# Splitting the last layer's columns 384 and 128, with the safety flag summed in one cell

### What is the reference?

```python
def reference(x, ctx, W0, a_self0, a_neigh0, b0, W1, a_self1, a_neigh1, b1, w_gating, w_linear):
    # x (4, 512, 512), ctx (4, 512, 128); two graph attention layers of 8 heads x 64
    adj = layernorm(x)
    h = gat_layer(ctx, adj, W0, a_self0, a_neigh0, b0)
    x = x + gat_layer(h, adj, W1, a_self1, a_neigh1, b1)
    # feed-forward in fp8 (e4m3): 512 -> 2 x 2048 -> 512
    y = layernorm(x)
    gate = gelu(qdot(y, w_gating[0]))
    return x + qdot(gate * qdot(y, w_gating[1]), w_linear)

def gat_layer(x, adj, W, a_self, a_neigh, b):
    feat = einsum('nf,hfo->hno', x, W)
    e = leaky_relu(self_term[:, :, None] + neigh_term[:, None, :], 0.2)
    e = e + -1e10 * (1.0 - adj)[None]
    return elu(concat_heads(softmax(e) @ feat + b))
```

### What was edited?

The last layer's columns are split 384 and 128 instead of 256 and 256, with the weight pieces cut to match: four of 4 blocks by 384 columns, then 8, 6 and 2 blocks by 128 columns. VectorE tests the first five for large values, and ScalarE sums the squares of the last two (before: of the last one). VectorE combines its tests ahead of the last two additions into a cell `bad` per partition, 0 or 1e30, and TensorE adds `bad` and the two late sums of squares over all partitions in one PSUM cell; a single comparison with the allowed maximum makes the flag. Each engine's announcement of the final branch moves from the program's head to a place behind its first work.

```diff
-HALF = D // 2
-WL_PARTS = [(0, 8, 0), (8, 8, 0), (0, 4, HALF), (4, 4, HALF), (8, 4, HALF), (12, 2, HALF), (14, 2, HALF)]
+COLUMNS = [(0, 384), (384, D)]
+WL_PARTS = [(0, 4, 0), (4, 4, 0), (8, 4, 0), (12, 4, 0), (0, 8, 1), (8, 6, 1), (14, 2, 1)]
...
+SQUARES_MAX = 0.99 * FP8_MAX ** 2
+BAD = 1e30
...
-        w8_linear = sb("w8_linear", [P, 2, HB, HALF], FP8)
+        w8_linear = [sb(f"w8_linear{c}", [P, HB, c1 - c0], FP8) for c, (c0, c1) in enumerate(COLUMNS)]
...
-        LATE = 1
+        LATE = 2
...
             sp.dma_start(W1[:, :, :], T["W1"]).then_inc(W1_loaded, 16)
-            for i, (t, c0) in enumerate(Y_PARTS):
+            announce(sp)
+            for i, (t, c0, c1) in enumerate(Y_PARTS):
                 sp.wait_ge(out_ready, i + 1)
-                sp.dma_start(T["out"][t * P:(t + 1) * P, c0:c0 + HALF], out_t[:, t, c0:c0 + HALF]).then_inc(stored, 16)
+                sp.dma_start(T["out"][t * P:(t + 1) * P, c0:c1], out_t[:, t, c0:c1]).then_inc(stored, 16)
...
-            pe.wait_ge(ok_ready, 1)
-            pe.matmul(ok_ps[0:1, 0:1], ok_min[:, 0:1], ones[:, 0:1], start=True, stop=True).then_inc(ok_summed, 1)
+            pe.wait_ge(bad_ready, 1)
+            pe.matmul(ok_ps[0:1, 0:1], bad[:, 0:1], ones[:, 0:1], start=True, stop=False)
+            for i in range(LATE):
+                pe.wait_ge(squared, PAIRS // 2 + i + 1)
+                mm = pe.matmul(ok_ps[0:1, 0:1], late_sumsq[:, i:i + 1], ones[:, 0:1], start=False, stop=(i == LATE - 1))
+            mm.then_inc(bad_summed, 1)
...
             see(f"g{PAIRS - 1}")
-            see("l0")
-            see("l1")
+            for i in range(4):
+                see(f"l{i}")
             halve_seen(256)
             add_rows(0)
             add_rows(1)
-            see("l2")
-            see("l3")
             see("l4")
-            halve_seen(128)
-            see("l5")
-            step(V.tensor_reduce(big[:, :], seen[:, 0:128], AX.X, ALU.max))
-            V.tensor_scalar(ok[:, NT:NT + 1], big[:, :], 1.0, None, ALU.is_lt)
+            step(V.tensor_reduce(big[:, :], seen[:, 0:256], AX.X, ALU.max))
+            mark(V.tensor_scalar(ok[:, NT:NT + 1], big[:, :], 1.0, None, ALU.is_lt))
+            dve.wait_ge(squared, PAIRS // 2)
+            step(V.tensor_scalar(ok[:, NT + 1:], sumsq[:, :], SQUARES_MAX, None, ALU.is_lt))
+            step(V.tensor_reduce(ok_min[:, :], ok[:, :], AX.X, ALU.min))
+            V.tensor_scalar(bad[:, :], ok_min[:, :], -BAD, BAD, ALU.mult, ALU.add).then_inc(bad_ready, 1)
             add_rows(2)
             add_rows(3)
-            dve.wait_ge(squared, PAIRS // 2 + LATE)
-            step(V.tensor_scalar(ok[:, NT + 1:], sumsq[:, :], 0.99 * FP8_MAX ** 2, None, ALU.is_lt))
-            V.tensor_reduce(ok_min[:, :], ok[:, :], AX.X, ALU.min).then_inc(ok_ready, 1)
-            dve.wait_ge(ok_summed, 1)
-            V.tensor_scalar(bad_flag[0:1, 0:1], ok_ps[0:1, 0:1], P - 0.5, None, ALU.is_lt).then_inc(flag_ready, 1)
+            dve.wait_ge(bad_summed, 1)
+            V.tensor_scalar(bad_flag[0:1, 0:1], ok_ps[0:1, 0:1], SQUARES_MAX, 0.5, ALU.is_lt, ALU.is_lt).then_inc(flag_ready, 1)
...
-        hints = [(engine, engine.mark_branch_hint_location()) for engine in engines]
-        fast_program(nc, T, S, sem, bad_flag, flag_ready, stored)
+        hints = []
+
+        def announce(engine):
+
+            hints.append((engine, engine.mark_branch_hint_location()))
+
+        fast_program(nc, T, S, sem, bad_flag, flag_ready, stored, announce)
```

More of the change, by code:

```diff
@@ L48, with fast_program @@
 FAST_STORES = 4
-def fast_program(nc, T, S, sem, bad_flag, flag_ready, stored):
+SQUARES_MAX = 0.99 * FP8_MAX ** 2
+BAD = 1e30
+def fast_program(nc, T, S, sem, bad_flag, flag_ready, stored, announce):
     with ExitStack() as st:
@@ L108, in fast_program @@
         rms = sb("rms", [P, NT])
-        sumsq = sb("sumsq", [P, PAIRS // 2 + LATE])
+        sumsq = sb("sumsq", [P, PAIRS // 2])
+        late_sumsq = sb("late_sumsq", [P, LATE])
+        bad = sb("bad", [P, 1])
         peak = sb("peak", [P, 3])
@@ L117, in fast_program @@
         big = sb("big", [P, 1])
-        ok = sb("ok", [P, NT + 1 + PAIRS // 2 + LATE])
+        ok = sb("ok", [P, NT + 1 + PAIRS // 2])
         ok_min = sb("ok_min", [P, 1])
@@ L133, in fast_program @@
         peak_all_ps = bank[0][:, P:P + 3]
-        Y_PARTS = [(t, c0) for c0 in (0, HALF) for t in range(OT)]
-        y_ps = [bank[i][:, 0:HALF] for i in (1, 2, 7, 0)]
+        Y_PARTS = [(t, c0, c1) for c0, c1 in COLUMNS for t in range(OT)]
+        y_ps = [bank[i][:, 0:c1 - c0] for i, (_, c0, c1) in zip((1, 2, 7, 0), Y_PARTS)]
         ok_ps = bank[5]
@@ L188, in fast_program @@
         out_ready = sem("out_ready")
-        ok_ready = sem("ok_ready")
-        ok_summed = sem("ok_summed")
+        bad_ready = sem("bad_ready")
+        bad_summed = sem("bad_summed")
         def weights(piece):
@@ L196, in weights @@
                 return w8_gating[:, i, :], wg_loaded[i]
-            k, n, c0 = WL_PARTS[i]
-            return w8_linear[:, c0 // HALF, k:k + n, :].rearrange("p k d -> p (k d)"), wl_loaded[i]
+            k, n, c = WL_PARTS[i]
+            return w8_linear[c][:, k:k + n, :].rearrange("p k d -> p (k d)"), wl_loaded[i]
         def sync_program(sp):
@@ L223, in gpsimd_program @@
             G.memset(ones_b[:, :], 1.0).then_inc(consts_set, 1)
+            announce(pool)
             pool.wait_ge(x_loaded[XPARTS - 1], 16)
@@ L282, in tensor_program @@
             keep_warm(56, bank[2])
+            announce(pe)
             pe.wait_ge(idents_ready, 2)
@@ L364, in tensor_program @@
                 gate_and_up(j, 0, OWN, True)
-            for i, (first, n, c0) in enumerate(WL_PARTS):
+            for i, (first, n, c) in enumerate(WL_PARTS):
                 pe.wait_ge(wl_loaded[i], 16)
[L368 to L371, removed]
                 for t in range(OT):
                     for k in range(first, first + n):
-                        if t == 0 and not last and k % PAIR == 0:
+                        if t == 0 and k % PAIR == 0:
                             pe.wait_ge(acts_ready, k // PAIR + 1)
-                        mm = pe.matmul(y_ps[c0 // HALF * OT + t], acts8[:, k, t * P:(t + 1) * P], w8_linear[:, c0 // HALF, k, :],
+                        mm = pe.matmul(y_ps[c * OT + t], acts8[:, k, t * P:(t + 1) * P], w8_linear[c][:, k, :],
                                        start=(k == 0), stop=(k == HB - 1))
-                    if last:
+                    if first + n == HB:
                         mm.then_inc(y_ready, 1)
-            pe.wait_ge(ok_ready, 1)
-            pe.matmul(ok_ps[0:1, 0:1], ok_min[:, 0:1], ones[:, 0:1], start=True, stop=True).then_inc(ok_summed, 1)
+            pe.wait_ge(bad_ready, 1)
[4 more added lines that the diff above has]
+            mm.then_inc(bad_summed, 1)
         def scalar_program(act):
@@ L392, in scalar_program @@
             act.dma_start(b1[0:1, :], T["b1"]).then_inc(b1_loaded, 16)
+            announce(act)
             square_x(0)
@@ L459, in scalar_program @@
                 act.wait_ge(loaded, 16)
-                sum_squares(PAIRS // 2 + i, values)
+                act.wait_ge(squared, PAIRS // 2 + i)
+                A.activation(square[:, 0, 0:values.shape[1]], values, ACT.Square, accum_out=late_sumsq[:, i:i + 1]).then_inc(squared, 1)
         def vector_program(dve):
@@ L493, in vector_program @@
             mark(V.memset(seen[:, :], 0))
+            announce(dve)
             def find_tops(t):
@@ L608, in add_rows @@
             def add_rows(i):
-                t, c0 = Y_PARTS[i]
+                t, c0, c1 = Y_PARTS[i]
                 dve.wait_ge(y_ready, i + 1)
-                V.tensor_tensor(out_t[:, t, c0:c0 + HALF], y_ps[i], x1[:, t, c0:c0 + HALF], ALU.add).then_inc(out_ready, 1)
+                V.tensor_tensor(out_t[:, t, c0:c1], y_ps[i], x1[:, t, c0:c1], ALU.add).then_inc(out_ready, 1)
             see(f"g{PAIRS - 1}")
-            see("l0")
-            see("l1")
+            for i in range(4):
+                see(f"l{i}")
             halve_seen(256)
@@ L734, in _ @@
                 sp.dma_start(stage[:, j * GW:(j + 1) * GW], T["wg"][j]).then_inc(weights_loaded, 16)
-            for i, (k, n, c0) in enumerate(WL_PARTS):
-                sp.dma_start(w_linear[:, k:k + n, c0:c0 + HALF], T[f"wl{i}"].rearrange("p (k d) -> p k d", d=HALF)).then_inc(weights_loaded, 16)
+            for i, (k, n, c) in enumerate(WL_PARTS):
+                c0, c1 = COLUMNS[c]
+                sp.dma_start(w_linear[:, k:k + n, c0:c1], T[f"wl{i}"].rearrange("p (k d) -> p k d", k=n)).then_inc(weights_loaded, 16)
             for l in range(2):
@@ L1031, in lay_out @@
     }
-    for i, (k, n, c0) in enumerate(WL_PARTS):
-        arrays[f"wl{i}"] = wl[k:k + n, :, c0:c0 + HALF].transpose(1, 0, 2).reshape(P, n * HALF)
+    for i, (k, n, c) in enumerate(WL_PARTS):
+        c0, c1 = COLUMNS[c]
```

(1 more changed line is left out.)

### Where does the old version spend its time?

One profiled execution on the slowest core, in us unless ns is written; L12 is line 12 of the kernel. 1 busy time (PEld: TensorE's weight loads), 2 busy tenths in 40 slices (PEclk: granted clock), 3 DMA queues, 4 the chain that ended last, 5 costly groups with the idle time before them and its releaser, 6 DMA issues.

```text
span 55.0 us, 1123 instructions; the slowest of 8 cores (53.4 to 55.0 us)
## 1 busy us (share of the span) xinstructions
PE 47.7 (87%) x406; PEld 38.8 (71%) x406; DVE 38.4 (70%) x102; ACT 32.1 (58%) x63; POOL 11.5 (21%) x30
## 2 busy tenths in 40 slices
PE   2999998999999995998974999999999977948920
PEld 2999966958475682885564998888889847826700
DVE  0702979369129549919954598999999999994770
ACT  0902762040279886421781499999999999940310
POOL 3400019995000000040034997000000000000000
DMA  0289999999999999999999999999999999996005
GB/s 0 61 322 209 244 296 290 292 237 103 73 89 91 85 83 75 91 89 83 83 88 89 84 88 81 83 88 94 85 79 83 75 85 104 83 87 175 14 16 174
DMA packets 3319, 6.40 MB, mean 116 GB/s; under 512 B 369, under 2 KB 1521, under 8 KB 3186
## 3 DMA queue, kind: packets, MB, share of 16 engines
q0 software_dynamic: 2160, 3.15, 70.5%
q1 hardware_dynamic: 1152, 3.18, 19.8%
q10 hardware_dynamic: 2, 0.00, 0.0%
HBM read 15.24 MB, written 0.52 MB: 287 GB/s over the span
## 4 chain that ended last, share of the span: by engine, by line
DMA 40%; PE 28%; DVE 17%; POOL 6%; ACT 3%; issue 2%; SPq 0%; DVEq 0%
DMA f_w_linear<-wl 33%; DMA s_x_t<-x 8%; PE f_bank L314 7%; PE f_bank L299 4%; PE f_bank L306 4%; PE f_bank L274 3%; PE f_bank L259 3%; PE f_bank L376 3%; POOL f_w_linear L235 3%; DVE f_top L496 2%; DVE f_x L538 2%; DVE f_x_less L535 2%; DVE f_bn L543 2%; DVE f_xq L552 2%; POOL f_rms L246 2%
## 5 line engine op out<-in xcount | busy, mean ns | idle before, releaser
L342 PE MATMUL f_bank<-f_x_T,f_w_gating 128*128 128x256 fp8e4 (+1 forms) x160 | 14.4, 251 | 0.0
L342 PEld LDWEIGHTS f_bank<-f_x_T,f_w_gating 128*128 128x128 fp8e4 x160 | 13.0, 98 | 1.3
L376 PE MATMUL f_bank<-f_w_linear,f_acts 128*128 128x256 fp8e4 x64 | 7.7, 273 | 1.6 <-DMA f_w_linear<-wl 1.6
L254 PE MATMUL f_bank<-f_idle 128*128 128x128 bf16 x84 | 7.6, 270 | 1.1 <-DVE f_idle L489 1.1
L376 PEld LDWEIGHTS f_bank<-f_w_linear,f_acts 128*128 128x128 fp8e4 x64 | 5.9, 98 | 3.2 <-DMA f_w_linear<-wl 2.6
L254 PEld LDWEIGHTS f_bank<-f_idle 128*128 128x128 bf16 x84 | 7.2, 126 | 1.1 <-DVE f_idle L489 1.1
L314 PE MATMUL f_bank<-s_W,f_h_T 128*128 128x256 f32 x32 | 7.7, 390 | 0.0
L314 PEld LDWEIGHTS f_bank<-s_W,f_h_T 128*128 128x128 f32 x32 | 5.6, 189 | 1.6 <-DVE f_h_T L528 0.5
L235 POOL DMA_DIRECT2D f_w_gating<-wg x8 | 4.4, 590 | 6.1 <-DMA s_x_t<-x 6.1
L486 DVE SCALAR_TENSOR_TENSOR f_seen<-f_w_gating,f_seen 128x512 uint32<-128x512 uint32 x8 | 5.5, 684 | 0.0
L451 ACT ACTIVATE f_gelu<-f_gate 128x512 bf16<-128x512 bf16 x8 | 5.0, 630 | 0.3
(11 more groups left out here) (91 smaller groups left out, 59.2 us busy)
## 6 DMA issues: line engine op xcount, KB each, us to landing
f_w_gating<-wg POOLq DMA_DIRECT2D x8, 256.0 KB, 17.7
s_x_t<-x SPq DMA_DIRECT2D x2, 512.0 KB, 5.4
s_W<-W SPq DMA_DIRECT2D x1, 1024.0 KB, 11.4
s_first<-first SPq DMA_DIRECT2D x1, 546.0 KB, 8.2
f_w_linear<-wl POOLq DMA_DIRECT2D x2, 256.0 KB, 22.3
out<-f_e SPq DMA_DIRECT2D x4, 128.0 KB, 2.1
f_w_linear<-wl POOLq DMA_DIRECT2D x3, 128.0 KB, 17.3
f_w_linear<-wl POOLq DMA_DIRECT2D x2, 64.0 KB, 18.2
```

The source lines that it names most:

```text
L254: pe.matmul(free_bank[:, 0:P], idle[:, :], idle[:, :], start=True, stop=True)
L342: mm = pe.matmul(dst[j % 2][:, i * OWN + r0:i * OWN + r1], w[:, g, k, i * P:(i + 1) * P], x_T[:, k, r0:r1], start=(k == 0), stop=(k == KD ...
L376: mm = pe.matmul(y_ps[c0 // HALF * OT + t], acts8[:, k, t * P:(t + 1) * P], w8_linear[:, c0 // HALF, k, :], start=(k == 0), stop=(k == HB ...
```

### What were the times without the change?

| what | value |
|---|---|
| time, median of 3 (lowest to highest) | 56.75 us (56.45 to 57.15) |
| profiled execution, its own time | 56.79 us |
| its span on the slowest core (core 6) | 55.0 us |
| spans of the eight cores | 53.4 to 55.0 us |
| granted TensorE clock | 1.00 on seven cores, 0.996 on one |
| TensorE, VectorE, ScalarE, GpSimd busy | 87%, 70%, 58%, 21% of the span |
| chain that ended last, by engine | DMA 40%, PE 28%, DVE 17%, POOL 6%, ACT 3% |
| a store of 128 KB, issue to landing (median of 4) | 2.1 us |

### Did it help?

New time over old: 0.9906, so faster.

The changed kernel takes 56.43 us, median of 17 runs, against 56.86 us for the kernel before in 17 runs. The ratio is 0.9906, with a 95% interval of 0.9881 to 0.9931: it is faster by 0.53 us (0.0094 x 56.86), with 0.39 to 0.68 us as bounds. Ratios, and medians of the time outside the longest span, are taken over undisturbed executions only, so a ratio can differ a little from that of two medians, while the profiled executions of two experiments, the announcement alone (57.34 us) and the split alone (56.66 us), were disturbed ones.

The account below looks back on a forecast made before the run. After the last weights VectorE was taken as the limit, up to the last store: the tail costs about 0.3 us, earlier weights and the moved hint give back 0.3, so nothing gained: 56.8 us, range 56.1 to 57.4.

Parts of the forecast that it names:

- The last store sets the end, and it comes later.: Tail: last store issued near 53.6 against 53.03, behind the last addition; half the bytes give back perhaps 0.2 us.
- The flag is written about as before, at 53.6.: Tail: the flag skips two tests and a reduction behind the additions, so it is written near 53.6, against 53.51.
- VectorE becomes the limit.: Tail from the fourth weight piece at 49.2: about 4.1 us of VectorE work, last addition ending near 53.4 against 52.95.
- TensorE stays off the path.: Last layer: 128-column matmuls at about 60 ns, the last 32 about 1.9 us from 50.4, sums ready near 52.3, as before.
- The weights land 0.2 us sooner.: Last weights: large stores start two microseconds later and compete less, so the weights may land 0.2 us earlier.
- The announcement gives at most 0.1 us.: Program head: the branch hint leaves the front of the x load, saving 0.05 and its issue, 0.1 us at most.

### Why was the prediction wrong?

The prediction was 56.8 us, with nothing gained; the kernel took 56.43 us, and by the ratio to the kernel before, 0.9906, it became 0.53 us (0.39 to 0.68) faster. The range of 56.1 to 57.4 held the time, but the gain is clear of the noise, and the way to the end that the prediction added up was not the one that set the time.

**The main cause.** Behind the last matmul the kernel has two ways to its end: the last stores, for whose landing SyncE waits, and the safety flag, which every engine reads and branches on. Before, the flag's way ended last, and the change shortened it on both sides of the flag. From the last matmul to the written flag it took 1.28 us before and 0.87 us after (medians of the eight cores). Then every engine reads the flag and branches; TensorE's read took 710 ns on average before and 516 ns after. That is 0.6 us less, and 0.53 us came through, since now the store's way ends last. The same sum can be made from the last matmul on: to the end of the span it took 2.57 us before and 2.51 us after (medians of the eight cores), and the part of the time outside the longest span fell from 1.85 to 1.39 us, together 0.52 us. That the flag's way counts was shown by a pause of 0.60 us ahead of the flag with every store left in place: it cost 0.59 us (0.26 to 0.92).

By the measured times most of the gain comes with the small last columns: with the split alone the time was 0.9926 (0.9878 to 0.9975) of before, and with the old columns and pieces but the last two additions and stores cut to 128 columns, the rest left out, it was 0.9933 (0.9891 to 0.9975). The two additions stand ahead of the old flag and fell from 0.75 to 0.48 us. The traces of these two kernels account for 0.29 and 0.25 us, in the distance from the last matmul to the flag (1.12 and 1.16 us) and in TensorE's read, where 0.42 and 0.38 us were measured. What makes the rest is open.

**The last store sets the end, and it comes later.** This step failed, in both of its parts. The prediction placed the last issue 0.6 us later and took back 0.2 us for the smaller store. Against the last matmul the issue did not come later at all: it ends 1.08 us behind it before and 1.09 us after (medians). By the clock it was later on the slowest core (53.80 instead of 53.46), because the matmuls there ended later. The smaller store gave back what was taken: from issue to landing 1.65 us on the slowest core instead of 1.82 us. And the store had not been the last thing. The time outside the longest core's span tells which way ends last: it was 1.80 to 1.86 us in every kernel whose flag is written after SyncE's last issue, and 1.38 to 1.40 us in every kernel whose flag is written before it. On the slowest core of nine of the ten kernels the span ends with SyncE; with the split alone it ends with TensorE's branch, 0.04 us behind SyncE. When the flag is late, work that the span does not show runs some 0.46 us past it. That this follows from the other engines' way from the flag through their branches (379 to 482 ns on TensorE over the cores, 64 to 84 ns on the other engines) is argued from these rows and was not isolated. The slack of the store's way was measured: with the last store cut in two its way grew by about 0.8 us and the part outside the span fell from 1.83 to 1.38 us, so that the time grew by 0.45 us (0.24 to 0.67).

**The flag is written about as before, at 53.6.** The number was hit, at 53.63, on a core where the last matmul ended 0.36 us later than on the slowest core before (52.75 and 52.39). Counted from that matmul the flag came 0.4 us sooner. The prediction counted it from VectorE's queue, and so hid the gain of the new flag and of the small additions. On that core the flag waited for neither: VectorE's part was ready at 52.04, and the sum that came last was ScalarE's, of the squares of the last weight piece, at 53.20. To hit 53.6 was luck.

**"VectorE becomes the limit."** The sum was right and its place was not. From the fourth piece on VectorE had 3.9 us of work (0.56 + 0.42 + 1.02 + 0.41 + 0.42, four small steps in 0.61, and 0.49), against the predicted 4.1. But on the slowest core that work was done up to the last additions at 52.04, and they waited until 52.68 for matmuls, so the 0.45 us that the prediction put on VectorE's account were not paid there. On three of the eight cores the additions started after the last matmul had ended, on one of them by 1.0 us; that core's span was 55.0 us, 0.1 us under the longest, so there the step held.

**"TensorE stays off the path."** Its pace was nearly right: 16 matmuls of 128 columns took 1.07 us, 67 ns each, where the prediction took about 60 from a row that gives 66, so the last 32 need 2.1 us and not 1.9. The rest of the step failed. On the slowest core the matmuls stood between the last weights and the end, since the piece of six blocks landed only at 51.64 us, and they ended at 52.75, against the predicted 52.3.

**The new flag and the split.** The prediction did not see that the two need each other. The new flag alone gave 0.9991 (0.9960 to 1.0023): it brought the flag 0.4 us nearer to the last matmul, but its small steps stand ahead of the last additions, and the last issue ended 1.32 us instead of 1.08 us behind that matmul. With the small columns the last additions and stores are short enough for this not to matter much. Whether the new flag adds anything to the split is not settled. By the traces it should, since it brings the flag to 0.87 us behind the last matmul where the split alone leaves it at 1.12 us; by the times it did not show: split and new flag together, without the later announcement, gave 0.9935 (0.9883 to 0.9987), the split alone 0.9926 (0.9878 to 0.9975).

**The weights land 0.2 us sooner.** No trace shows it: in the profiled executions the last piece landed at 52.07 us on the slowest core after and at 51.73 us before, and the medians of the eight cores are 51.0 and 50.8 us. With the old columns and pieces and only the last additions and stores made smaller, a gain as large as the split's was there (0.9933 and 0.9926), so earlier weights are not needed to explain it.

**The announcement gives at most 0.1 us.** The first load moved from 0.85 to 0.75 us. With the announcement alone the time was 1.0011 (0.9959 to 1.0063), which neither shows nor excludes 0.1 us. The Trainium skill, Advanced Engine Details and Errata, Control Flow Timing, gives a compare-and-branch about 108 ns. Here the trace differs: 64 to 84 ns on four engines, and 379 to 482 ns on TensorE over the cores of the kernel before and after.

### What carries over to other kernels?

When a kernel ends with a flag that every engine reads, the end of the last store and the end of the kernel are two different ways; take the time outside the longest span as a reading of its own, and follow the flag's chain through the reads and branches behind it. Make the last unit of work small, because its addition stands ahead of both the store and the flag. Shortening one of two ways that end within half a microsecond of each other pays only up to the other, so price both before moving a check ahead of the last store.

### What did the runs show of the hardware that was not expected?

- Reading the flag from SBUF into a register took an engine 0.46 to 0.79 us, and its length depends on when it falls. TensorE's read took 710 ns on average where it came 0.2 us behind the issue of the second of two stores of 128 KB, 533 ns where these were of 64 KB, 491 ns when the same program wrote the flag 0.6 us later, and 517 ns with stores of 128 KB when the new flag was written 0.45 us ahead of the last issue's end. So smaller stores are not needed for the shorter read; an earlier or a later flag gives it too.
- The span alone misleads here. With the new flag alone the mean of the eight spans grew from 54.27 to 54.59 us, while no change of the time was measured (0.9991), because the part outside the longest span shrank from 1.83 to 1.40 us.
- TensorE's branch on the flag takes 379 to 482 ns where those of the other engines take 64 to 84 ns.
- On three of the eight cores of the changed kernel one of the last two weight pieces landed late: 1.6 to 2.1 us behind the piece before it, where the piece of six blocks took 0.9 to 1.0 us and the last one 0.2 to 0.5 us on the others. The slowest core is one of the three: the two stores of 384 columns were issued there from 50.17 to 50.99 us, and the late piece landed at 51.64 us. The other cores issued the same stores and had no late piece; whether the stores held it up here was not tried.
